# Attention scores as matmuls on four 32-row groups in a gated cross-attention and expert layer

### What is the reference?

```python
x = x + tanh(g_xattn[0]) * attention(layernorm(x), ctx, ctx, Wq, bq, ..., Wo, bo)
    q, k, v = heads(Q @ Wq + bq), heads(K @ Wk + bk), heads(V @ Wv + bv)
    scores = einsum('bhqd,bhkd->bhqk', q, k) / sqrt(16)
    out = einsum('bhqk,bhkd->bhqd', softmax(scores), v)     # then @ Wo + bo
x = x + tanh(g_ffn[0]) * ffn(layernorm(x), Wg, W1, W2, W3)
    logits = x @ Wg                       # 8 experts
    top_vals, top_idx = top_k(logits, 2)  # weights: softmax of the two
    for e in range(8):
        h = silu(x @ W1[e]) * (x @ W2[e])
        out = out + (h @ W3[e]) * weights[..., e]
```

### Which lines change?

A pair of heads now fills a group of 32 rows. Each score matmul contracts over the 32 rows of one group and two heads (154 columns), eight matmuls for a tile, and each of the four groups writes a PSUM bank of its own, which takes the two banks of the former third score target and of `bank_o`. What was in `bank_o` shares `bank_x`, with waits that keep the two users apart. `kblock` is a quarter as large. On TensorE the output projection moves to the end of the step; on VectorE the scores come first, as one maximum over all four banks and two subtractions, and normalisation of the values, residual, statistics and a copy of the logits (in two pieces, one step earlier than before) follow. The first group's `top` moves from step 12 to 11, and the loop of steps ends at 10. The line that gave VectorE an order of its own late in the attention now gives it the common one.

```diff
@@ -57,11 +57,13 @@
     HK = HID // P
     T = B * S
     TT = T // P
-    HEADS_HALF = P // HD
+    ROWS = 32
+    PAIR = ROWS // HD
+    GROUPS_OF_ROWS = P // ROWS
+    GROUP_HEADS = HEADS // GROUPS_OF_ROWS
     FLAT = HEADS * KEYS
     PCH = -(-FLAT // P)
     VW = HD + 1
-    BANK_HEADS = 6
     TOPK = 2
     SQ = 1.0 / float(HD) ** 0.5
     EPS = 1e-5
@@ -76,7 +78,7 @@
 
     READY = [-(-(b * P * TOPK - E * (P - 1)) // P) for _, b in GROUPS[:-1]] + [NT]
     COLS = max(b - a for a, b in zip([0] + READY, READY))
-    LOOP_A = (6, 12)
+    LOOP_A = (6, 10)
     LOOP_E = ((NT - 1 - (NT - 1 - 10) // 2 * 2, NT - 1),)
     SCHEDULE = ([("A", t) for t in range(LOOP_A[0])] + [("loop A",) + LOOP_A] + [("A", t) for t in range(LOOP_A[1], TT + 2)]
                 + [("E", 0), ("A", TT + 2), ("A", TT + 3), ("top", 1, 0), ("E", 1), ("top", 1, 1), ("weights", 1), ("E", 2), ("ranks", 1), ("slots", 1, 0), ("slots", 1, 1), ("E", 3),
@@ -92,8 +94,8 @@
     AHEAD.insert(AHEAD.index(("A", TT + 1)) + 1, ("A", TT + 2))
 
 
-    BEHIND_MAX = {12: [("top", 0, 0)], 13: [("slots", 0, 0)], 15: [("tables", 0, 0)]}
-    BEHIND_SUB = {12: [("top", 0, 1)], 13: [("slots", 0, 1), ("weights", 0)], 15: [("tables", 0, 1)], 16: [("tables", 0, 2)]}
+    BEHIND_MAX = {11: [("top", 0, 0)], 13: [("slots", 0, 0)], 15: [("tables", 0, 0)]}
+    BEHIND_SUB = {11: [("top", 0, 1)], 13: [("slots", 0, 1), ("weights", 0)], 15: [("tables", 0, 1)], 16: [("tables", 0, 2)]}
 
     SCATTERS = {13: (0, 1), 14: (0, 2), 15: (0, 1), 16: (1, 2), 17: (1, 0)}
     RANK_EXPERT_STEP = 2
@@ -114,15 +116,16 @@
         def sem(name):
             return stack.enter_context(nc.semaphore(name))
 
-        bank = [stack.enter_context(nc.psum_tensor(f"bank{i}", [P, 512], F32)) for i in range(6)]
-        score_banks = stack.enter_context(nc.psum_tensor("score_banks", [P, 2, 512], F32))
+        bank = [stack.enter_context(nc.psum_tensor(f"bank{i}", [P, 512], F32)) for i in range(4)]
+        score_banks = stack.enter_context(nc.psum_tensor("score_banks", [P, GROUPS_OF_ROWS, 512], F32))
 
 
         ident = sb("ident", [P, P])
         ones_f = sb("ones_f", [P, P])
         before_b = sb("before_b", [P, P], BF16)
         ones_b = sb("ones_b", [P, P], BF16)
-        kmask = sb("kmask", [P, HEADS_HALF])
+        kmask = sb("kmask", [P, P // HD])
+        pair_mask = sb("pair_mask", [P, PAIR])
         vmask = sb("vmask", [P, PCH, SPAN])
         expert_step_c = sb("expert_step_c", [P, NG, E])
         desc = sb("desc", [P, E])
...
@@ -168,7 +171,8 @@
         repeated = setup_buffer(3 * KEYS, KEYS)
         st1 = setup_buffer(6 * TT).rearrange("p (t s) -> p t s", t=TT)
         assert setup_at[0] >= 0
-        kblock = low_area[:, (E - 1) * low_words:].rearrange("p (b m h k) -> p b m h k", b=B, m=DK, h=HEADS_HALF)
+        kblock = low_area[:, E * low_words:E * low_words + kblock_words].rearrange(
+            "p (b m h k) -> p b m h k", b=B, m=DK, h=PAIR)
         vblock = sb("vblock", [P, B, PCH, SPAN, VW])
 
 
...
@@ -334,13 +340,13 @@
         out_written = sem("out_written")
 
 
-        bank_x, bank_o, bank_pv = bank[0], bank[1], bank[2]
-        bank_p = [bank[3], bank[4]]
-        scores_last = bank[5]
+        bank_x, bank_pv = bank[0], bank[1]
+        bank_p = [bank[2], bank[3]]
+        oT_psum, xnT_psum, attn_psum = bank_x[:, 0:D], bank_x[:, D:2 * D], bank_x[:, D:2 * D]
         logits_psum = bank_pv[:, HEADS * VW:HEADS * VW + E]
         ranks_psum = bank_pv[:, 512 - 2 * NGT * E:512].rearrange("p (a t e) -> p a t e", a=2, e=E)
         assert HEADS * VW + E <= 512 - 2 * NGT * E
-        q_psum = bank_x[:, D:2 * D].rearrange("p (k n) -> p k n", k=DK)
+        q_psum = bank_x[:, 0:D].rearrange("p (k n) -> p k n", k=DK)
         pv_psum = bank_pv[:, 0:HEADS * VW].rearrange("p (h w) -> p h w", h=HEADS)
 
         N_POOL_SETUP = [0]
@@ -348,7 +354,7 @@
 
 
         u_psum, v_psum = score_banks[:, 0, :], score_banks[:, 1, :]
-        xT_psum, hT_psum, y_psum = scores_last[:, 0:D], bank_x[:, :], bank_o[:, 0:D]
+        xT_psum, hT_psum, y_psum = score_banks[:, 2, 0:D], bank_x[:, :], score_banks[:, 3, 0:D]
 
         def bcast(ap, axis, n):
             shape = list(ap.shape)
...
@@ -695,7 +701,9 @@
                 for g in range(3):
                     if g == 1 and middle(t, 2, TT + 2):
                         act.wait_ge(oT_in_psum, t - 1)
-                        act.copy(oT.rearrange("p k n -> p (k n)"), bank_o[:, 0:D]).then_inc(oT_ready, 1)
+                        if middle(t, 0, TT - 1):
+                            act.wait_ge(xnT_in_psum, t + 2)
+                        act.copy(oT.rearrange("p k n -> p (k n)"), oT_psum).then_inc(oT_ready, 1)
                     if g == 1 and middle(t, 0, TT - 1):
                         evacuate_xnT(t + 1, other)
 
...
@@ -804,7 +814,7 @@
 
             def spread_values(b):
 
-                pe.wait_ge(v_ready, b + 2)
+                pe.wait_ge(v_ready, B + 1)
                 pe.wait_ge(pool_step, N_REPEATED[0])
                 for c in range(PCH):
                     shift, heads = c * P % KEYS, min(SPAN, HEADS - head0[c])
@@ -829,13 +839,12 @@
                     pe.wait_ge(q_ready, t + 1)
                     if middle(t, 1, TT):
                         pe.wait_ge(shifted_ready, t)
-                    for m, h0, h1 in ((0, 0, 6), (0, 6, 8), (1, 8, 12), (1, 12, 16)):
-                        target = scores_last if h0 // BANK_HEADS == 2 else score_banks[:, h0 // BANK_HEADS, :]
-                        at = h0 % BANK_HEADS * KEYS
-                        half0 = m * HEADS_HALF
-                        ins = pe.matmul(target[:, at:at + (h1 - h0) * KEYS], qT[:, m, :],
-                                        kblock[:, parity, m, h0 - half0:h1 - half0, :].rearrange("p h k -> p (h k)"),
-                                        start=True, stop=True)
+                    for m in range(DK):
+                        for g in range(GROUPS_OF_ROWS):
+                            row, at = g * ROWS, m * PAIR * KEYS
+                            ins = pe.matmul(score_banks[:, g, at:at + PAIR * KEYS], qT[row:row + ROWS, m, :],
+                                            kblock[row:row + ROWS, parity, m, :, :].rearrange("p h k -> p (h k)"),
+                                            start=True, stop=True)
                     ins.then_inc(scores_in_psum, 1)
                 if isinstance(t, int) and t == 0:
                     spread_values(0)
@@ -848,24 +857,22 @@
                     if middle(t, 3, TT + 2) and not (isinstance(t, int) and t < 3):
                         pe.wait_ge(x1_ready, t - 2)
                     for k in range(DK):
-                        ins = pe.transpose(bank_o[:, k * P:(k + 1) * P], o_sb[:, k * P:(k + 1) * P], ident[:, :])
+                        ins = pe.transpose(oT_psum[:, k * P:(k + 1) * P], o_sb[:, k * P:(k + 1) * P], ident[:, :])
                     ins.then_inc(oT_in_psum, 1)
                 if middle(t, 0, TT - 1):
                     transpose_xn(t + 1, other)
 
                 transpose_group(t, other, 1)
                 values(t, other, 0, 4)
-                if isinstance(t, int) and t == TT + 1:
-                    project_out(t)
                 transpose_group(t, other, 2)
+                values(t, other, 4, 8)
                 if middle(t, 0, TT - 1):
                     project_q(t + 1, other)
                 if isinstance(t, int) and t == 0:
                     spread_values(1)
-                values(t, other, 4, 8)
-                if middle(t, 2, TT + 1):
+                values(t, other, 8, PCH)
+                if isinstance(t, int) and t == TT + 1:
                     project_out(t)
-                values(t, other, 8, PCH)
                 if isinstance(t, int) and t == RANK_STEP:
                     rank_products(0)
                 if middle(t, 3, TT + 3):
@@ -877,12 +884,16 @@
                         ins = pe.matmul(logits_psum, probsT[:, PCH + k, :], wg_sb[:, k, :],
                                         start=k == 0, stop=k == DK - 1)
                     ins.then_inc(pv_in_psum, 1)
+                if middle(t, 2, TT + 1):
+                    project_out(t)
 
             def project_out(t):
 
                 pe.wait_ge(oT_ready, t - 1)
+                if middle(t, 0, TT - 1):
+                    pe.wait_ge(q_ready, t + 2)
                 for k in range(DK):
-                    ins = pe.matmul(bank_o[:, D:2 * D], oT[:, k, :], wo_sb[:, k, :], start=k == 0, stop=k == DK - 1)
+                    ins = pe.matmul(attn_psum, oT[:, k, :], wo_sb[:, k, :], start=k == 0, stop=k == DK - 1)
                 ins.then_inc(attn_in_psum, 1)
 
             def transpose_group(t, other, g):
@@ -1056,10 +1067,11 @@
             ins.then_inc(kT_ready, 1)
             dve.wait_ge(kT_ready, 1)
             dve.wait_ge(pool_step, N_POOL_SETUP[0])
+            done(dve.tensor_reduce(pair_mask[:, :], kmask[:, :].rearrange("p (g j) -> p j g", j=PAIR), AX_X, ALU.add))
```

(118 more changed lines are left out.)

### Where does the old version spend its time?

One profiled execution on the slowest core, in us unless ns is written; L12 is line 12 of the kernel. 1 busy time (PEld: TensorE's weight loads), 2 busy tenths in 40 slices (PEclk: granted clock), 3 DMA queues, 4 the chain that ended last, 5 costly groups with the idle time before them and its releaser, 6 DMA issues.

```text
span 400.2 us, 8025 instructions
## 1 busy us (share of the span) xinstructions
PE 350.3 (88%) x2174; PEld 262.5 (66%) x2195; DVE 221.0 (55%) x589; ACT 147.9 (37%) x296; POOL 199.4 (50%) x284
## 2 busy tenths in 40 slices
PE   3799999999997987968899669999999999999940
PEld 3588889888886876844566446666666666666630
DVE  1876776767779777544768404444444444444420
ACT  1135455454444443222533214333433344334410
POOL 7836658568474678862177732333333333333330
PEclk9999999999998898557999959999999999999995
DMA  6915577583856465452257433333333333333226
GB/s 192 369 29 158 151 242 222 164 248 94 260 165 188 159 187 160 158 160 67 40 123 185 122 66 51 59 53 56 55 62 54 53 53 53 53 53 53 40 29 220
DMA packets 38819, 49.06 MB, mean 123 GB/s; under 512 B 4614, under 2 KB 29549, under 8 KB 38765
## 3 DMA queue, kind: packets, MB, share of 16 engines
q0 software_dynamic: 15728, 21.96, 25.6%
q1 hardware_dynamic: 22709, 26.75, 22.0%
q10 hardware_dynamic: 360, 0.08, 0.1%
HBM read 35.98 MB, written 14.90 MB: 127 GB/s over the span
## 4 chain that ended last, share of the span: by engine, by line
PE 53%; DMA 14%; POOL 12%; issue 7%; DVE 7%; SPq 3%; ACT 1%; POOLq 0%; DVEq 0%; ACTq 0%
PE score_banks L943 8%; PE score_banks L949 7%; PE score_banks L945 7%; POOL sorted_rows L487 7%; DMA wh_sb<-in_L_ffn_W_dram 4%; PE bank L943 4%; PE bank L945 4%; PE bank L949 4%; PE bank L918 3%; PE bank L968 3%; DMA accumulator<-probsT,ids 3%; PE score_banks L836 3%; PE bank L932 2%; DMA w_piece<-in_L_ffn_W_dram 2%; PE bank L801 2%
## 5 line engine op out<-in xcount | busy, mean ns | idle before, releaser
L496 POOL DMA_INDIRECT accumulator<-probsT,ids x39 | 61.0, 1565 | 123.2 <-ACT probsT L742 116.1
L1319 DVE TENSOR_TENSOR small_area<-bank,hTh 128x512 bf16<-128x512 f32 x39 | 27.0, 691 | 83.8 <-ACT hTh L733 83.8
L943 PE MATMUL score_banks<-wh_sb,xTh 128*128 x156 | 57.1, 448 | 1.3 <-DVE small_area L1307 1.2
L707 ACT COPY probsT<-bank 128x512 f32<-128x512 f32 (+1 forms) x50 | 28.7, 575 | 67.8 <-PE bank L901 51.7
L949 PE MATMUL score_banks<-wh_sb,small_area 128*128 x156 | 48.9, 394 | 0.0
L945 PE MATMUL score_banks<-low_area,xTh 128*128 x136 | 43.6, 390 | 1.6 <-issue 0.2
L918 PEld LDWEIGHTS bank<-vblock,probsT 128*128 128x128 f32 x320 | 43.5, 203 | 1.9 <-issue 0.3
L918 PE MATMUL bank<-vblock,probsT 128*128 128x34 f32 (+1 forms) x320 | 43.2, 278 | 0.1
L487 POOL DMA_INDIRECT sorted_rows<-rows,slot x32 | 33.1, 1035 | 12.9 <-issue 8.4
L742 ACT ACTIVATE probsT<-bank,weight 128x256 f32<-128x256 f32 x39 | 18.5, 475 | 53.9 <-DMA accumulator<-probsT,ids 21.2
L730 ACT ACTIVATE wqo_sb<-score_banks 128x512 f32<-128x512 f32 x39 | 23.4, 599 | 31.9 <-PE score_banks L949 31.8
(11 more groups left out here) (170 smaller groups left out, 653.0 us busy)
## 6 DMA issues: line engine op xcount, KB each, us to landing
w_piece<-in_L_ffn_W_dram SPq DMA_DIRECT2D x48, 256.0 KB, 3.8
wh_sb<-in_L_ffn_W_dram POOLq DMA_DIRECT2D x24, 512.0 KB, 5.7
probs<-sorted_rows SPq DMA_DIRECT2D x39, 130.0 KB, 2.1
accumulator<-rows SPq DMA_DIRECT2D x16, 128.0 KB, 1.9
rows<-in_x_dram SPq DMA_DIRECT2D x2, 896.0 KB, 8.0
sorted_rows<-w_piece SPq DMA_DIRECT2D x9, 130.0 KB
accumulator<-probsT,ids POOLq DMA_INDIRECT x39, 3.8
sorted_rows<-rows,slot POOLq DMA_INDIRECT x32, 3.6
```

Source lines behind the costliest of these rows:

```text
L496: pool.indirect_dma_start(out=acc, out_offset=bass.IndirectOffsetOnAxis(ap=ids[:, j:j + 1].bitcast(U32), axis=0), in_=y_sb[j % 2], in_offs ...
L707: act.copy(probsT[:, c0:c1, :].rearrange("p k n -> p (k n)"), bank_p[(3 * other + g) % 2][:, (c0 - 4 * g) * P:(c1 - 4 * g) * P]).then_inc( ...
L943: pe.matmul(psum, high[:, k, :], wh_sb[:, bass.ds(e, 1), c, n:n + width], start=k == 0, stop=False)
L1319: dve.tensor_tensor(hTl.rearrange("p k n -> p (k n)"), hT_psum, hTh.rearrange("p k n -> p (k n)").bitcast(F32), ALU.subtract).then_inc(hTl ...
```

### How fast was the old version?

| | before |
|---|---|
| median of 3 runs | 408.88 us (401.01 to 411.77) |
| the profiled execution | 401.95 us, span 400.2 us |
| mean granted TensorE clock | 0.931 |
| PE busy in the span | 350.3 us (88%) |
| PEld busy | 262.5 us (66%) |
| DVE busy | 221.0 us (55%) |
| POOL busy | 199.4 us (50%) |
| ACT busy | 147.9 us (37%) |

### What was expected?

The prediction took TensorE to bound the kernel where the change acts (busy 10.00 of 10 us). Scores 0.9 us and new order 0.2 us save 1.1 us in about eleven steps, 12 us: 408.9 - 12 = 397 us, range 385 to 410.

### Did it help?

Slower: a run takes 4.3% more time than it did.

The changed kernel took 418.98 us (median of 4 executions, 416.27 to 420.90) beside 405.46 us for the kernel before (median of 4, 401.01 to 411.77): a ratio of 1.043, 95% interval 1.035 to 1.051, so it is slower. Executions of one and the same kernel differ here by how long TensorE stays at its lower clock; a ratio compares the least disturbed ones, a median takes all. The profiled execution took 420.9 us, span 419.1 us, mean granted clock 0.869 (before 0.931).

A forecast was written before the change was run, and what follows sets the result against it.

The forecast's parts named there:

- The size of the scores: TensorE's score matmuls per tile: sixteen narrow records cost 0.55 to 1.66 us instead of 2.18; about 0.9 us expected to come in.
- the new order: VectorE's step: normalisation and residual behind the scores, fused maxima, subtraction as two operations; counted as 0.2 us.
- The rival of the forecast: Less busy TensorE loses its clock; four steps at twice their 6.4 us add 20 to 25 us, about 419 us; slower 0.12.
- The shorter step that the forecast saw: Steps that TensorE paces: about 7.6 us instead of 8.7, 1.1 us saved in about eleven steps, 12 us.
- That the expert stage is unchanged: Behind the attention steps: routing and scatter only start earlier and the expert stage stays as it was; no saving counted.

### Why was the prediction wrong?

Forecast were 397 us (385 to 410) and faster; the changed kernel took 418.98 us and is slower by 4.3% (interval 3.5 to 5.1%).

**The size of the scores lay within its bounds.** The forecast put the sixteen narrow score records between 0.55 us (four row groups at once) and 1.66 us (one after another) and counted on about 0.9 us less per tile. They take 0.81 us at full clock, 2.18 - 0.81 = 1.37 us less, so more came in than the forecast counted on. The same sixteen records on all 128 rows take 2.26 us. The Trainium skill's page "TensorEngine Tiling (Array Packing)", Tiling Modes, says that tiles work independently and in parallel; the trace agrees, with 0.81 instead of 2.26 us, a factor of 2.8.

**The step that failed: the new order was counted as a gain of 0.2 us.** The forecast took VectorE's new order as normalisation and residual moved behind the scores, with fewer instructions, and did not follow whom the moved operations wait for. The order also put a subtraction that forms the low half of a piece of the expert weights between the maxima and the score subtraction. SyncE asks for that piece behind the store of the residual, as it did before, and the residual is now late in the step. So a transfer lies in the loop from one residual to the next: in one step 0.9 us from the residual's start to the request, 4.15 us of waiting, and the score subtraction, another low half and the next residual behind it, 10.0 us from residual to residual where it was 8.4. Waits for pieces rose from 4.3 to 20.1 us on VectorE and from 13.8 to 21.6 us on GpSimd. This is the main cause: with nothing but the load queue turned round (the pieces asked for ahead of the store of the residual) the changed kernel took 404.95 us instead of 418.98, and the two waits fell to 0.8 and 0.2 us, with the same bytes to move. Moving VectorE's low halves to the end of the step did not do it (414.48 us): GpSimd then waited 27.1 us for its piece, asked for by the same queue, and TensorE 18.4 us for the normalised rows that GpSimd makes behind it. With VectorE's low halves right behind the residual the time was 422.22 us. Moving one low half forward in the kernel before cost 4.5 us (409.24 beside 404.71), which points to the early use and the late request together.

**The rival of the forecast came true as well, but for another reason.** It said that a less busy TensorE might lose its clock, and priced that at about 419 us with a chance of 0.12 for slower. That the price met the measured 418.98 us is luck: it was four steps at half clock and nothing for the feed, with 6.4 us a step that none of its rows gives (8.7 - 2.18 leaves 6.5). The clock was indeed 0.50 from 20 to 52 us, and the first residual came at 49.91 us instead of 39.14. But being less busy is not what lost it: with 1.9 us of other matmuls in its wait ahead of the first scores the clock fell nevertheless, and the kernel took 418.80 us. The matmuls on 32 rows did it. With the score matmuls on all 128 rows (sums over the four groups, at the same work behind them), in the changed order, the clock held at 1.00 to 90 us and the kernel took 411.68 us, 7 us less with more work. And in the kernel before, its scores put on the first 32 rows at the same columns and the same busy time, the clock fell to 0.50 and the time rose from 404.99 to 436.40 us. The mean granted clock was 0.828 to 0.916 in the 31 executions with scores on 32 rows, and 0.915 to 0.952 in the 52 on 128 rows that were run for the experiments. Full rows do not rule a fall out: with them and the pieces asked for first, the profiled execution had 0.63 from 20 to 30 us. What the score matmuls give by being shorter, they take from every other matmul that runs while the clock is low. The Trainium skill's page "TensorE: Matmul & The Clock Gate", Part 1: The HAM clock gate, ties the clock to how busy the engine has been; here TensorE was busy for 10.00 of 10 us at a clock of 0.50, so the measurement decides.

**With both causes undone nothing of the loss is left.** Medians of the four combinations, with the ratio to the kernel before of the same chip:

| | pieces asked for behind the store | ahead of it |
|---|---|---|
| scores on 32 rows | 418.98 us, 1.043 | 404.95 us, 0.976 |
| scores on 128 rows | 411.68 us, 1.028 | 405.06 us, 0.997 |

With both undone the kernel stands where it was before (interval 0.989 to 1.004), so nothing else in the new order shows in the time. But the queue turned round also takes away waits that the kernel before has (4.3 and 13.8 us), and it was not turned round there: a further cost of the new order, as large as what that may give, is not excluded. The two causes do not simply add up. With the feed mended the 32 rows are worth about 2% in the executions that keep the clock longest, and nothing in the median (404.95 against 405.06 us). The shorter step that the forecast saw is there while the clock is full: with the pieces ahead of the store a step then takes 7.8 us (scores at 46.37, 54.11, 61.99 and 69.86 us), close to the 7.6 us forecast, instead of 8.7. Earlier and later steps of the same execution run in part at the lower clock (0.50 from 20 to 40 us, 0.66 from 80 to 90 us).

**That the expert stage is unchanged was right.** The first sorted tile, with which it starts, is loaded 19.0 us later, and the span is 18.9 us longer, so the loss lies ahead of it.

What stays open: why the same kernel keeps its clock longer in some executions than in others (394.68 to 410.45 us with the pieces ahead of the store); whether it is the fewer rows themselves that lose the clock or the change between matmuls on 32 and on 128 rows, which no run separates; what asking for the pieces first would give in the kernel before; and how the loss divides between the late residual and the early low half, since the output projection was not moved back by itself.

### What carries over to other kernels?

When a change reorders an engine, follow for each operation that moves who asks for its data and what that request waits for: a transfer that was covered by a whole step can become part of the loop, and then it is the request, in the load queue, that has to move, for all its users at once. A wait that disappears from one engine may turn up on another that gets its data from the same queue; look at all of them before the theory is dropped. And a matmul made shorter by using fewer rows has to be judged by the granted clock of the whole stretch, not by its own duration.

### What did the hardware show that was not expected?

TensorE lost its clock with no gap in its work: with score matmuls on 32 rows instead of 128, same columns, it was busy for 10.00 of 10 us at a granted clock of 0.50 (1.2 GHz) from 60 to 70 us, where the kernel with full rows had 1.00. Four row groups at once finish sixteen records of 154 columns in 0.81 us instead of 2.26 us; on one group alone the 32 rows save no time at all (1.82 us for six records, as against 1.80 us on full rows, both at full clock).
